# Stacks of queries and keys awaited by halves, and a new order of a batch's steps

### Which function is being tuned?

```python
# attention: 16 heads of 16 channels, low-rank q and k
q = einsum('bhtr,hrd->bhtd', einsum('btd,hdr->bhtr', xn, q_a), q_b)   # k likewise
v = (xn @ v_w.T + v_b).reshape(B, T, H, HD).transpose(0, 2, 1, 3)
att = softmax(where(causal, einsum('bhtd,bhsd->bhts', q, k) / sqrt(HD), min))
attention = (att @ v) back to (B, T, D) @ o_w.T + o_b
# ffn: each of 8 experts picks its 128 tokens of each sequence (k = 512 * 2 / 8)
probs = softmax(xn @ choice_w.T)                  # over the experts
G, I = top_k(swapaxes(probs, -1, -2), 128)
h = silu(xn[I] @ w1[e]);  x_mlp = h @ w2[e]
ffn = zeros.at[b, I].add(G[..., None] * x_mlp)
```

### Which lines change?

The two tables get another order. Value products that stood at different units now stand at one in several slots (`pv` 0 to 3 of slot 1 all behind unit 5). The four tiles of queries and keys are made in the order query, key of the first eight heads, then query, key of the others, in every batch. One semaphore for each buffer and half of the heads replaces one for each buffer, so score products of the first two groups wait for the first half alone, those of the last two for the second, and the copies into a stacked tile are held back by half batches of transposed scores too. The two ranking steps of a slot move from units 0 and 6 to 2 and 7.

```diff
--- before.py
+++ after.py
@@ -42,16 +42,16 @@
 
 
 PROJECTIONS = (
-    [(0, "xload", 2, 0), (0, "yt", -1, 0), (0, "mid", 1, 3), (4, "yt", -1, 1), (7, "lnstat", 2, 0), (8, "v", 1, 0), (9, "v", 1, 1), (9, "v", 1, 2), (9, "lnstat", 2, 1), (9, "o", -1, 0)],
-    [(4, "lnapply", 2, 0), (6, "v", 1, 3), (6, "o", -1, 1), (7, "o", -1, 2), (8, "o", -1, 3)],
-    [(0, "xt", 2, 0), (2, "xres", 0, 0), (2, "xt", 2, 1), (2, "xadd", 0, 0), (9, "qk_first", 2, 0), (9, "qk", 2, 0), (9, "qk_first", 2, 1)],
-    [(0, "qk", 2, 1), (0, "mid", 2, 0), (2, "mid", 2, 1), (8, "qk_first", 2, 2), (8, "qk", 2, 2), (9, "mid", 2, 2), (9, "qk_first", 2, 3), (9, "qk", 2, 3)])
+    [(0, "yt", -1, 0), (0, "mid", 1, 1), (1, "xload", 2, 0), (1, "mid", 1, 3), (4, "yt", -1, 1), (9, "v", 1, 0), (9, "v", 1, 1)],
+    [(1, "v", 1, 2), (1, "o", -1, 0), (1, "lnstat", 2, 0), (2, "lnstat", 2, 1), (3, "v", 1, 3), (3, "o", -1, 1), (5, "lnapply", 2, 0), (7, "o", -1, 2), (7, "o", -1, 3)],
+    [(0, "xres", 0, 0), (3, "xt", 2, 0), (3, "xt", 2, 1), (5, "xadd", 0, 0), (6, "qk_first", 2, 0), (9, "qk", 2, 0)],
+    [(0, "qk_first", 2, 2), (1, "mid", 2, 0), (3, "qk", 2, 2), (7, "mid", 2, 2), (8, "qk_first", 2, 1), (8, "qk", 2, 1), (9, "qk_first", 2, 3), (9, "qk", 2, 3)])
 
 SUMS = (
-    [(2, "pv", 0, 0), (2, "pv", 0, 1), (2, "maxt", 2, 0), (5, "pv", 0, 2), (6, "pv", 0, 3), (7, "ytr", 0, 0), (7, "maxd", 2, 0)],
-    [(1, "pv", 0, 0), (3, "pv", 0, 1), (3, "maxt", 2, 0), (3, "maxd", 2, 0), (5, "pv", 0, 2), (5, "pv", 0, 3), (9, "ytr", 0, 0)],
-    [(1, "pv", 0, 0), (3, "pv", 0, 1), (3, "maxt", 2, 0), (4, "maxd", 2, 0), (5, "pv", 0, 2), (5, "pv", 0, 3), (7, "ytr", 0, 0)],
-    [(2, "pv", 0, 0), (3, "maxt", 2, 0), (3, "pv", 0, 1), (5, "pv", 0, 2), (5, "pv", 0, 3), (6, "maxd", 2, 0), (7, "ytr", 0, 0)])
+    [(2, "pv", 0, 0), (2, "pv", 0, 1), (2, "maxt", 2, 0), (3, "maxd", 2, 0), (6, "pv", 0, 2), (6, "pv", 0, 3), (7, "ytr", 0, 0)],
+    [(5, "pv", 0, 0), (5, "pv", 0, 1), (5, "pv", 0, 2), (5, "pv", 0, 3), (5, "maxt", 2, 0), (5, "maxd", 2, 0), (9, "ytr", 0, 0)],
+    [(1, "pv", 0, 0), (1, "pv", 0, 1), (1, "maxt", 2, 0), (4, "maxd", 2, 0), (5, "pv", 0, 2), (5, "pv", 0, 3), (7, "ytr", 0, 0)],
+    [(2, "pv", 0, 0), (2, "pv", 0, 1), (5, "maxt", 2, 0), (5, "pv", 0, 2), (5, "pv", 0, 3), (7, "ytr", 0, 0), (8, "maxd", 2, 0)])
 
 
 def slot_steps(b, g):
@@ -84,7 +84,7 @@
 
 RANK_OPS = 3 * (CAP // 8) - 1
 
-RANK_PLACES = (0, 6)
+RANK_PLACES = [2, 7]
 RANK_FIRST = 29
 FETCH_PLACES = (0, 2, 4, 6)
 FETCH_FIRST = NG - PICKS - 1
@@ -137,10 +137,10 @@
     out += [("wo", 0, 0), ("wo", 1, 0), ("v", 0, 2), ("v", 0, 3), ("lnapply", 1, 0)]
     for t in range(UN):
         out.append(("score", 0, t))
-        out += {2: [("xt", 1, 0)], 4: [("xt", 1, 1)], 6: [("bias", 0, 0)], 7: qk(1, 0), 9: qk(1, 1)}.get(t, [])
+        out += {2: [("xt", 1, 0)], 4: [("xt", 1, 1)], 6: [("bias", 0, 0)], 7: qk(1, 0), 9: qk(1, 2)}.get(t, [])
     for t in range(UN):
         out += [("score", 1, t)] + [("maxt", 0, 0)] * (t == 2) + [("maxd", 0, 0)] * (t == 3)
-        out += {1: [("mid", 1, 0)] + qk(1, 2), 4: [("mid", 1, 1)] + qk(1, 3), 6: [("mid", 1, 2)], 8: [("mid", 1, 3)]}.get(t, [])
+        out += {1: [("mid", 1, 0)] + qk(1, 1), 4: [("mid", 1, 2)] + qk(1, 3), 6: [("mid", 1, 1)], 8: [("mid", 1, 3)]}.get(t, [])
     for t in range(UN):
         out += [("scoret", 0, t), ("score", 2, t)] + [("maxt", 1, 0)] * (t == 3) + [("maxd", 1, 0)] * (t == 4)
         out += [("ob", 0, 0)] * (t == 5)
@@ -370,8 +370,7 @@
             hi_done = sem("hi_done")
             mid_done = sem("mid_done")
             lo_done = sem("lo_done")
-            stacked = [sem(f"stacked{u}") for u in range(2)]
-            first_heads = sem("first_heads")
+            stacked = [[sem(f"stacked{u}{m}") for m in range(2)] for u in range(2)]
             logit_done = sem("logit_done")
             score_ready = sem("score_ready")
             score_done = sem("score_done")
@@ -437,17 +436,17 @@
 
             def landed_by(b):
 
-                return STACK_DMAS * (b // 2 + 1) - (STACK_DMAS // 2 if b % 2 == 0 else 0)
-
-            def turn(n, k):
-
-                return (0, 2, 1, 3)[k] if n == 0 else k
+                return STACK_DMAS // 2 * (b // 2 + 1)
+
+            def turn(k):
+
+                return (0, 2, 1, 3)[k]
 
             def rest_of(n, k):
 
                 if n == 0 and k % 2 == 1:
                     return qstk[1][:, 2 * (k // 2):2 * (k // 2) + 2, :].rearrange("p h t -> p (h t)").bitcast(fp32)
-                return rest[turn(n, k) % 2][:]
+                return rest[turn(k) % 2][:]
 
             def split(step, at):
                 return at(split_of[step] + 1, S_PAIR)
@@ -489,13 +488,13 @@
                             sp.dma_start(xn_v[at(n, 2)], xn[:]).then_inc(xn_stored, 16)
                         elif kind == "mid":
 
-                            if n >= 2 and k == 0:
-                                sp.wait_ge(scoret_ready, at(UN * GB * (n - 1), 8 * UN))
+                            if n >= 2 and k < 2:
+                                sp.wait_ge(scoret_ready, UN * (GB * (n - 2) + GB // 2 * (k + 1)))
                                 sp.sem_inc(sp_past, 1)
-                            sp.wait_ge(lo_done, at(GB * n + turn(n, k) + 1, 2 * GB))
+                            sp.wait_ge(lo_done, at(GB * n + turn(k) + 1, 2 * GB))
                             side, m = divmod(k, 2)
                             stk = (qstk, kstk)[side][n % 2]
-                            landed = first_heads if n == 0 and m == 0 else stacked[n % 2]
+                            landed = stacked[n % 2][m]
                             if n == 0 and k == 2:
                                 continue
                             for t, term in enumerate(TERMS):
@@ -556,7 +555,8 @@
                                     for last in (("v", B - 1, TT - 1), ("qk", B - 1, 3)):
                                         pool.wait_ge(shared_ready[bank_of(last)], filled(last, at))
                                 elif n < PICKS - 1:
-                                    pool.wait_ge(stacked[(B - 1) % 2], landed_by(B - 1))
+                                    for m in range(2):
+                                        pool.wait_ge(stacked[(B - 1) % 2][m], landed_by(B - 1))
                                 else:
                                     pool.wait_ge(scoret_ready, UN * GB * (B - 1))
                             gather(nc, moe, xn_dram, n, k)
@@ -570,9 +570,9 @@
                             nc.gpsimd.tensor_tensor(rstd[:], vareps[:], mhalf[:], ALU.pow).then_inc(rstd_done, 1)
                         elif kind == "mid":
 
-                            pool.wait_ge(mid_done, at(GB * n + turn(n, k) + 1, 2 * GB))
+                            pool.wait_ge(mid_done, at(GB * n + turn(k) + 1, 2 * GB))
                             if n >= 1:
-                                pool.wait_ge(stacked[(n - 1) % 2], landed_by(n - 1))
+                                pool.wait_ge(stacked[(n - 1) % 2][k % 2], landed_by(n - 1))
                             nc.gpsimd.tensor_tensor(qk_part[2][:, k, :], rest_of(n, k), qk_part[1][:, k, :],
                                                     ALU.subtract).then_inc(lo_done, 1)
                         elif kind == "scoret":
@@ -659,10 +659,8 @@
                             nc.scalar.activation(yt_hi[:, k, :], src[:], ACT.Copy).then_inc(hi_done, 1)
                         elif kind == "qk":
                             act.wait_ge(shared_ready[p], filled(step, at))
-                            if n == 1 and k == 0:
-                                act.wait_ge(first_heads, STACK_DMAS // 2)
-                            if n >= 1 and k == 0:
-                                act.wait_ge(stacked[(n - 1) % 2], landed_by(n - 1))
+                            if n >= 1 and k < 2:
+                                act.wait_ge(stacked[(n - 1) % 2][k], landed_by(n - 1))
                             nc.scalar.activation(qk_part[0][:, k, :], src[:], ACT.Copy).then_inc(hi_done, 1)
                         elif kind == "mid":
                             qk = ("qk", n, k)
@@ -689,10 +687,10 @@
                                 .then_inc(max_in[n % 2], 16)
                         elif kind == "stack":
 
-                            act.wait_ge(lo_done, turn(n, k) + 1)
+                            act.wait_ge(lo_done, turn(k) + 1)
                             act.sem_inc(act_past, 1)
                             for t, term in enumerate(TERMS):
-                                act.dma_start(kstk[0][t:KS:len(TERMS), 0:H // 2, :], qk_part[term[1]][:, k, :]).then_inc(first_heads, 16)
+                                act.dma_start(kstk[0][t:KS:len(TERMS), 0:H // 2, :], qk_part[term[1]][:, k, :]).then_inc(stacked[0][0], 16)
                         elif kind == "scoret":
                             act.wait_ge(scoret_ready, at(UN * n + k + 1, 8 * UN))
                             if k == 0 and n >= 2:
@@ -820,7 +818,7 @@
```

(8 more changed lines are left out.)

### What does the profiler show before the change?

The page is one execution under the profiler, slowest core; times in us unless marked ns, Lnnn a source line. Parts: engine busy times, 40 slices in busy tenths (PEclk is TensorE's granted clock), DMA queues, the critical chain, the costliest instruction groups (busy, mean ns, idle before and its releaser), DMA issues. The chain is left out here.

```text
span 1223.5 us, 26313 instructions
## 1 busy us (share of the span) xinstructions
PE 1156.1 (94%) x8558; PEld 808.0 (66%) x8558; DVE 1012.4 (83%) x3396; ACT 683.7 (56%) x1334; POOL 699.0 (57%) x1021
## 2 busy tenths in 40 slices
PE   7799999999999999999999998889999999999994
PEld 6455565565555655555555554459889999999994
DVE  4798998989889999999999978779966777676762
ACT  4367667667667676767676665634333433343330
POOL 1235445445445344355355367755888888888874
PEclk9799999999999999999999999989999999999997
DMA  7534244244254343443442453225655665566753
GB/s 164 149 114 114 77 142 132 68 139 133 73 139 116 95 122 106 122 122 95 131 124 81 133 145 114 64 76 128 129 119 112 129 137 115 113 132 132 104 76 46
DMA packets 140380, 139.43 MB, mean 114 GB/s; under 512 B 24908, under 2 KB 132052, under 8 KB 140244
## 3 DMA queue, kind: packets, MB, share of 16 engines
q1 hardware_dynamic: 109540, 102.07, 29.3%
q0 software_dynamic: 24576, 33.57, 16.4%
q10 hardware_dynamic: 6128, 2.11, 0.8%
HBM read 53.22 MB, written 33.55 MB: 71 GB/s over the span
## 5 line engine op out<-in xcount | busy, mean ns | idle before, releaser
L850 DVE CUSTOM_DVE_ANT_0 junk<-bank,rowmask 128x256 bf16<-128x256 f32 (+3 forms) x1024 | 445.7, 481 | 33.4 <-PE bank L1016 30.1
L700 ACT ACTIVATE probs<-bank 128x512 f32<-128x512 f32 x640 | 365.4, 595 | 126.1 <-PE bank L1039 121.0
L585 POOL TENSOR_SCALAR_AFFINE_SELECT probs<-probs 128x256 f32<-128x256 f32 (+1 forms) x640 | 227.7, 370 | 237.4 <-ACT probs L700 232.9
L1016 PE MATMUL bank<-kstk,qstk 96*128 96x256 bf16 (+3 forms) x1024 | 247.7, 304 | 12.6 <-DMA kstk<-qk_part 6.9
L1039 PE MATMUL bank<-qstk,kstk 98*128 98x256 bf16 (+3 forms) x1024 | 249.1, 306 | 2.6 <-ACT probs L700 1.6
L1203 POOL DMA_INDIRECT out_rows<-mixed,rows x128 | 210.9, 1648 | 61.2 <-issue 36.6
L1061 PE MATMUL bank<-probs,vaug 128*32 128x512 f32 (+3 forms) x2048 | 180.5, 448 | 7.6 <-POOL probs L585 7.6
L1227 ACT ACTIVATE hid<-bank 128x512 f32<-128x512 f32 x128 | 76.6, 598 | 173.6 <-PE bank L1320 172.7
L1039 PEld LDWEIGHTS bank<-qstk,kstk 98*128 98x128 bf16 x1024 | 75.6, 98 | 137.3 <-ACT probs L700 92.7
L1338 PE MATMUL bank<-w_hi,hid_hi 128*128 128x256 f32 x512 | 147.3, 288 | 0.0
L1338 PE MATMUL bank<-w_hi,hid_lo 128*128 128x256 f32 x512 | 144.9, 283 | 0.0
(11 more groups left out here) (157 smaller groups left out, 2167.1 us busy)
## 6 DMA issues: line engine op xcount, KB each, us to landing
qstk<-qk_part SPq DMA_DIRECT2D x192, 128.0 KB, 2.4
kstk<-qk_part SPq DMA_DIRECT2D x186, 128.0 KB, 2.7
qstk<-in_L_ffn_w SPq DMA_DIRECT2D x32, 512.0 KB, 4.2
xln<-in_L_attn_hidden_states SPq DMA_DIRECT2D x16, 512.0 KB, 5.0
xn_rows<-xn SPq DMA_DIRECT2D x16, 512.0 KB, 2.9
xres<-in_L_attn_hidden_states SPq DMA_DIRECT2D x16, 512.0 KB, 4.0
out_rows<-xres SPq DMA_DIRECT2D x16, 512.0 KB, 3.4
out_rows<-mixed,rows POOLq DMA_INDIRECT x128, 3.9
```

Source lines behind the costliest of these rows:

```text
L585: nc.gpsimd.affine_select(out=block, in_=block, compare_op=ALU.is_ge, fill=0.0, base=0, pattern=[[0, len(cols)], [1, P]], channel_multipli ...
L700: nc.scalar.activation(probs[n % 2][:, 512 * k:512 * k + 512], SCORET[k % 2][:], ACT.Exp, scale=SCALE).then_inc(exp_done, 1)
L850: last = nc.vector.tensor_tensor_reduce(out=junk[k % 2][:, col:col + width], in0=SCORE[score_bank(UN * n + k)][:, col:col + width], in1=ro ...
L1016: last = nc.tensor.matmul(SCORE[score_bank(UN * n + k)][:, col:col + width], qstk[b % 2][0:KS, GH * g + h, P * i:P * i + P], kstk[b % 2][0 ...
```

### How long did it take before?

| | before |
|---|---|
| median of 3 runs | 1230.92 us (1224.98 to 1231.64) |
| the profiled execution's own time, and its span | 1225.27 us, 1223.5 us |
| TensorE matmul busy | 1156.1 us, 94% |
| VectorE busy | 1012.4 us, 83% |
| ScalarE, GpSimd busy | 683.7 us (56%), 699.0 us (57%) |
| value products (L1061), busy | 180.5 us in 2048 matmuls |

### Faster or slower?

Change in run time: -2.9%.

The changed kernel takes 1193.64 us (median of 4 runs, 1191.17 to 1197.6) against 1231.28 us for the kernel before beside it: the ratio is 0.9705, 95% interval 0.9657 to 0.9754, or 37.6 us less. The profiled execution took 1191.25 us, its span is 1189.5 us.

What follows compares the result with a forecast made beforehand. TensorE and VectorE were taken to share the pace in the attention batches, VectorE setting it from 390 to 690 us. Savings of 9.6 + 2 + 4 - 4, about 12 us off 1230.9, gave 1219 us, between 1207 and 1231.

Steps and rivals of the forecast that it cites:

- The joins: Attention batches where TensorE sets the pace: joining runs of value products saves about 1.1 us a batch, 9.6 us in all.
- The stacks' wait: At a batch's start: awaiting stacked tiles by halves mostly removes TensorE's 6.9 us of waits, worth perhaps 4 us.
- Hardly at all between 390 and 690 us: Batches with ranking added: VectorE sets the pace, so a saving on TensorE hardly counts there, taken as 2 us.
- The starvation charge of 4 us: Attention batches: four value products in one run hold TensorE 2.4 us, leaving VectorE short of scores; 4 us lost.

### Why was the prediction too small?

It forecast 1219 us, between 1207 and 1231; the kernel takes 1193.6 us. The direction was right, the size three times too small.

**The main cause: the halved wait allows an order in which VectorE is neither held up nor starved, and in that order the joined value products pay in full.** Three kernels, each measured against the kernel before, show it step by step: with the halved wait and the new tile order alone it took 1222.1 us (ratio 0.9954); with the split of the second half's query tile (a GpSimd subtraction of 1.16 us) moved from the last slot's end into the next batch as well, 1210.2 us (0.9819); with the new tables too, which is the whole change, 1193.6 us (0.9705). From one batch's copy of finished values to the next, the three steps are 0.64, 0.96 and 0.86 us of 46.91 in the early stretch (118 to 399 us), and 0.30, 0.94 and 0.63 of 47.39 in the late one. The halved wait is what all of it stands on: the changed kernel made to await both halves took 1300.1 us, with a stall of 5.5 to 6.3 us in each early batch and, from within the stall on, a granted clock of 0.50 for 3.4 or 6.8 us.

**The joins: right mechanism, wrong price, wrong condition.** The prediction took five joins at about 0.22 us each, 1.1 us a batch, wherever they stand. Moved alone, with the old waits and projections, they made the kernel slower (1237.5 us, ratio 1.0081), though in part through a granted clock that fell to 0.50 twice; with the halved wait added they made it slower too (1246.5 us, ratio 1.0106), since units empty of other work came in a row. In the new order they are worth more than predicted: with only the value products back at their old units, the changed kernel took 1222.7 us, 29 us more, and an early batch 46.14 us in place of 44.45, which is 0.34 us a join. These 1.69 us are more than the 0.86 that the new tables bring as a whole: without the joins, the other new places (projections, row maxima, ranking) made a batch 0.83 us longer than the 45.31 of the kernel with the split moved. So the two pay only together. The value products use a 128*32 tile of the array, all their neighbours but the transposed maxima 96*128, 98*128 or 128*128. The Trainium skill, TensorEngine Tiling (Array Packing), section Key Properties, says that changing the tiling mode drains TensorE; the trace agrees as far as it shows, with 0.31 us from the start of the last scores to that of a value run against about 0.2 to a projection, and 0.78 us for eight products of the second key tile that stand alone, against 0.67 where the transposed maxima, on the same 128*32 tile, follow.

**The stacks' wait: about right in size, with a second wait behind it.** The prediction took 6.9 us of listed waits and kept 4; the halved wait and the tile order alone gave 5.0 us. From start to start the stall at the first unit of slot 1 was 7.1 us in six batches alone, 1.2 us each, since the matmul's modelled end hides a part. Awaited by halves it went, but only 0.64 us a batch came back; the rest had turned into a stall on VectorE three units on.

**"Hardly at all between 390 and 690 us": this step failed most.** The prediction took VectorE to be at its limit there, busy 58 of 60 us, and its work unchanged, so it put the whole saving of that stretch at 2 us, 0.3 us a batch. The changed kernel gains 1.9 us a batch there, some 12 us in 6.4 batches. Part of VectorE's busy time was waiting. Once a batch the negated row maximum, a 16-column operation, took 1.14 us in place of 0.18, since GpSimd was at a 1.16 us subtraction. In the changed kernel none of them is over 0.7 us, and VectorE's busy time falls by 19.2 us in all, 26.0 to 13.1 us of it at this line. With that split and its neighbour moved and nothing else, the late batch fell by 0.94 us, nearly the 0.96 that the collision held; VectorE's busy time in it fell from 45.8 to 44.9 us and its idle time stayed at 1.2 to 1.3. The Trainium skill, SBUF — State Buffer, section "SBUF: two separate sides", says that VectorE and GpSimd share a port pair that one holds for its whole instruction while the other is blocked; the trace agrees, with 487.47 + 1.14 us against GpSimd's 487.42 + 1.16.

**The starvation charge of 4 us: real as a mechanism, absent here.** The prediction took 4 us back for long runs on TensorE that leave VectorE short of scores. It struck the two kernels with the joins and the old projections: with the halved wait, the joins raised VectorE's idle time in a late batch from 1.3 to 2.6 us, and TensorE's own waits for the row maxima from 5.4 to 16.1 us (118 to 700 us), as empty units in a row come ahead of the long runs. The changed kernel has 1.1 us of the one and 1.8 of the other. In its slot 1 the value and output projections alternate with empty units, each piece 1.5 us or less at units 1, 3 and 7, though the four joined value products behind unit 5 are one piece of 2.4 us, as the prediction had it.

What is not settled: the 3.2 us gained before the first batch's values, at another granted clock, and the share of the two ranking units, which were never moved alone. The late split moved two steps, and the early batch fell by 0.96 us as well, where VectorE was not taken to be the limit, so the collision and the order of GpSimd's work are not told apart fully.

### What carries over to other kernels?

Price a reordering by the place, not by the piece: the same five joins cost 10 us in one order and brought 29 in another. Where one engine needs 0.82 us a unit and another 0.45, spread the second's extra work so that several empty units do not stand in a row. And before an engine at 97% is called the limit, look at the least and the longest duration of its small operations: an outlier of six times the least can be a wait counted as work.

### What did the runs show of the hardware?

- A VectorE operation on 16 columns of SBUF takes 0.18 us, and 1.14 us when it starts just behind a 1.16 us GpSimd subtraction with two SBUF inputs. Writing it with two SBUF inputs in place of one changed nothing (1.14 us). The Trainium skill, GPSIMD Engine Reference, section Specifications, names two SBUF inputs, or a 2-port performance mode, as what makes VectorE contend with GpSimd. The second form agrees with that; in which mode the first ran, no run here shows.
- A run of fp32 value products on a 128*32 tile costs 0.16 us on its way in and out between the bf16 scores of slot 0 of the changed kernel, and 0.31 to 0.32 us in slots 1 and 3, so fp32 neighbours do not make it cheaper. In slot 2 it cost 0.61 us, and why stays open. The bf16 transpose on the same 128*32 tile costs 0.25 us more alone (0.70 against 0.45 us for the unit).
- The granted clock of TensorE fell from 1.00 to 0.50 (from 2.4 to 1.2 GHz) for 3.4 or 6.8 us at a time near TensorE's stalls: once in each of 13 batches with a stall of 4.2 to 6.3 us at one place, and in two of six early batches of the kernel with the joins alone, less than 2 us behind a stall of 1.5 to 1.6 us. Its four other early batches, with stalls of 1.4 to 1.8 us, kept 1.00.
